# Branch convolution and attention product of a two-layer image kernel: two stages made one, joined inside SBUF

## The diff under test

The two stages become `branch_and_attend` (tiles ba_). `t` is gone: after each copy out of PSUM, ScalarE issues two transfers from `xt` (now four small buffers) to `tt`, laid out by channel on 128 partitions x 3 x 1024 positions for each pair of bands. Channels 128 to 191 of two ranges of positions share the third slice of 128 partitions, so a unit of 1024 positions is 128 x 3 x 512. Each of 16 units needs seven matmuls of 512 columns (`mix`) into one three-bank PSUM tile, then two additions and three statistics on VectorE (`finish`). `v` and `x` have one buffer each (`vt`, `xin`). The convolution has five PSUM banks in place of eight. The ranking is done in four steps of twelve columns, all in the first pairs of bands. The barrier between the stages falls away.

```diff
+            def move(n):
+                s, q = divmod(n, CQ)
+                act.wait_ge(evacuated, n + 1)
...
+                for b in range(2):
+                    src = xt[:, n % NXT, b * W:(b + 1) * W]
+                    if 16 * q < LO:
+                        dst = tt[16 * q:16 * q + 16, s % 2, b, :]
+                    else:
+                        at = HI * b + 16 * q - LO
+                        dst = tt[at:at + 16, s % 2, 2, :]
+                    act.dma_start(dst, src).then_inc(moved[n % NXT], 16)
...
-                for b in range(2):
-                    act.dma_start(t[s, b].rearrange("(q p) w -> p q w", p=128), xt[:, s % 2, :, b * W:(b + 1) * W]).then_inc(stored[s % 2], 16)
...
+            def load_unit(k):                      # SyncE
+                sp.wait_ge(mixed_v, k)
+                unit_load(vt, v_rows, k, v_loaded)
+                sp.wait_ge(added, k)
+                unit_load(xin, x, k, x_loaded)
...
+            for i in range(4, NB):
+                load_step(i)                       # waits for turn(i - 2)
...
+                if i >= 6:
+                    k = i - 6
+                    store_unit(k)                  # waits for added k + 1
+                    load_unit(k + 1)
+            for k in range(NB - 6, NK):
+                store_unit(k)
+                if k + 1 < NK:
+                    load_unit(k + 1)
...
+            def mix(k):                            # TensorE
+                pe.wait_ge(w_copied, 1)
+                pe.wait_ge(v_loaded, 48 * (k + 1))
+                wait(pe, summed, k)
+                for b in range(2):
+                    mm(pa[:, b, :], w_low[:, :], vt[:, b, :], start=True, stop=False, skip_group_check=True)
+                    mm(pa[:, b, :], w_into[:, b, :], vt[:, 2, :], start=False, stop=True, skip_group_check=True)
+                for b in range(2):
+                    mm(pa[:, 2, :], w_out[:, HI - HI * b:HI - HI * b + LO], vt[:, b, :], start=b == 0, stop=False, skip_group_check=True)
+                mm(pa[:, 2, :], w_pair[:, :], vt[:, 2, :], start=False, stop=True, skip_group_check=True).then_inc(mixed_v, 1)
             for s in range(NS):
+                if s > 1:
+                    mix(2 * s - 2)
                 for q in range(CQ):
+                    if s == 1 and q == CQ // 2:
+                        weights()
+                        mix(0)
+                    if s > 1 and q == CQ // 2:
+                        mix(2 * s - 1)
...
+            def finish(k):                         # VectorE
+                s, h = divmod(k, 2)
+                out = tt[:, s % 2, :, h * U:(h + 1) * U]
+                dve.wait_ge(mixed_v, k + 1)
...
+                nc.vector.tensor_tensor(out, pa[:, :, :], out, ALU.add).then_inc(summed, 1)
...
+                dve.wait_ge(x_loaded, 48 * (k + 1))
+                nc.vector.tensor_tensor(out, out, xin[:, :, :], ALU.add).then_inc(added, 1)
...
+                for tile in range(3):
+                    last = nc.vector.bn_stats(bn[:, tile, k, :], out[:, tile, :])
...
             for s in range(NS):                    # VectorE; for s >= 2 turn(2 * s) waits for product 12 * (s - 1)
                 turn(2 * s)
+                if s >= 2:
+                    finish(2 * s - 4)
                 turn(2 * s + 1)
+                if s == 1:
+                    attention()
+                    spread_weights()
+                if s >= 2:
+                    finish(2 * s - 3)
+            for k in range(NK - 4, NK):
+                finish(k)
```

More of the change, by code:

```diff
@@ L868, in branch_conv @@
     CQ = CPG // 4
-    NBANK = 8
+    NBANK = 5
+    NXT = 4
+    U = 512
+    NK = 2 * NS
     NW = W // S
     RP = HEADS * CPG // 2
-    RJ = CPG // NS
+    RJ = 12
+    NRANK = CPG // RJ
+    NG = gate_sums.shape[1]
+    FIRST, SECOND = slice(0, HI), slice(HI, 2 * HI)
     PAIRS = [(dx, r) for dx in range(3) for r in range(0, ROUT, 2)]
[L874 to L879, removed]
+    with Stage(nc, "ba") as st:
         wc = st.sb("wc", [128, CPG, 3, JJ, ROUT])
@@ L882, in branch_conv @@
         z = st.sb("z", [128, 2, CPG, 2, W + 2])
-        xt = st.sb("xt", [128, 2, CQ, 2 * W])
-        gx = xt[0:DY * KT, 0, 0:ROUT // 2, :].rearrange("p a (b n) -> p (a b) n", n=128)
+        xt = st.sb("xt", [128, NXT, 2 * W])
+        tt = st.sb("tt", [128, 2, 3, 2 * U])
+        vt = st.sb("vt", [128, 3, U])
+        xin = st.sb("xin", [128, 3, U])
+        mask = tt[0:DY * KT, 0, 0, :].rearrange("p (r n) -> p r n", n=128)
+        gx = tt[0:DY * KT, 0, 1, :].rearrange("p (r n) -> p r n", n=128)
@@ L886, in branch_conv @@
+        taps = tt[0:DY * KT, 0, 2, 0:3 * C].rearrange("p (c x) -> p c x", x=3)
+        fcr = tt[0:DY * KT, 0, 2, 576:576 + G3 + 1]
+        ext = tt[0:DY * KT, 0, 2, 592:592 + 4 * G3].rearrange("p (a g) -> p a g", a=4)
+        fcx = tt[0:DY * KT, 0, 2, 640:768]
+        a, rank = (tt[0:RP, 0, 2, at:at + 2 * CPG].rearrange("p (g k) -> p g k", g=2) for at in (768, 864))
         QUARTERED = (1, NB - 1)
         QC = CPG // 4
-        a = st.sb("a", [RP, 2, CPG])
-        gt = st.sb("gt", [RP, 2, 2, RJ, CPG])
@@ L890, in branch_conv, with table, heads @@
-        eq = st.sb("eq", [RP, 2, 2, RJ, CPG])
-        rank = st.sb("rank", [RP, 2, CPG])
+        def table(base):
+            return base.rearrange("p (g j k) -> p g j k", g=2, j=RJ)
+        gt = [table(row3(ten[0:RP])[:, 0:2 * RJ * CPG]) for ten in (vt, xin)]
+        eq = [table(tt[0:RP, 1, :, :].rearrange("p a t -> p (a t)")[:, h * 2 * RJ * CPG:(h + 1) * 2 * RJ * CPG]) for h in range(2)]
+        def heads(ten, at):
+            return row3(ten[0:CPG])[:, at:at + HEADS * CPG].rearrange("p (n k) -> p n k", n=HEADS)
@@ new lines, in branch_and_attend @@
+        a_s, e = heads(vt, 2 * RJ * CPG), heads(vt, 2 * RJ * CPG + HEADS * CPG)
+        rank_s = heads(xin, 2 * RJ * CPG)
+        mx = st.sb("mx", [CPG, HEADS])
+        sm = st.sb("sm", [CPG, HEADS])
+        gsum = row3(xin[0:1])[:, 1344:1344 + NG]
+        g1 = st.sb("g1", [1, 1])
+        ones = st.sb("ones", [1, CPG])
+        kk = st.sb("kk", [CPG, 1])
+        pj = tt[0:CPG, 1, 2, 2 * U - HEADS * C:2 * U].rearrange("p (h o) -> p h o", h=HEADS)
+        ep = row3(xin[0:CPG])[:, 0:5 * 128].rearrange("p (s k) -> p s k", s=5)
@@ L892, in branch_conv @@
+        w_low = st.sb("w_low", [128, LO])
+        w_into = st.sb("w_into", [128, 2, LO])
+        w_out = st.sb("w_out", [128, LO + HI])
+        w_pair = st.sb("w_pair", [128, 128])
+        gm = vt[:, 0, :].rearrange("p (s d c) -> p s d c", s=2, d=2)
+        bn = st.sb("bn", [128, 3, NK, 6])
+        mv = st.sb("mv", [128, 3, 2])
+        sq = st.sb("sq", [128, 3, 2])
+        avg = st.sb("avg", [128, 2, 2])
+        ss = st.sb("ss", [128, 2, 2])
+        pa = st.ps("pa", [128, 3, U])
         po = [st.ps(f"p{k}", [128, 4 * W]) for k in range(NBANK)]
@@ L900, in branch_conv @@
         stored = [st.sem(f"stored{h}") for h in range(2)]
-        product, added, turned = map(st.sem, ("product", "added", "turned"))
+        moved = [st.sem(f"moved{k}") for k in range(NXT)]
+        product, evacuated, turned = map(st.sem, ("product", "evacuated", "turned"))
+        s_loaded, rank_loaded, gm_loaded, s_step, chain, count_done, expd, laid, w_product, w_blank, w_copied = map(
+            st.sem, ("s_loaded", "rank_loaded", "gm_loaded", "s_step", "chain", "count_done", "expd", "laid", "w_product", "w_blank", "w_copied"))
+        v_loaded, x_loaded, mixed_v, summed, added, counted, last_step, avg_done, rooted, s_stored = map(
+            st.sem, ("v_loaded", "x_loaded", "mixed_v", "summed", "added", "counted", "last_step", "avg_done", "rooted", "s_stored"))
         block = st.block()
+        v_rows = image(d)[2 * C:3 * C]
         SP_PIECES = ((0, 0, 2, 0, G3), (1, 0, 4, 8, 4), (0, G3, 3, 0, G3), (1, 4, 5, 0, G3), (0, 2 * G3, 4, 0, 8))
@@ L918, in _ @@
             sp.dma_start(fcr[:, :], mixing).then_inc(wl, 16)
-            sp.dma_start(mask[:, :, :].rearrange("p r n -> p (r n)"), row_mask).then_inc(wl, 16)
-            sp.dma_start(taps[:, :, :].rearrange("p c x -> p (c x)"), branch_taps).then_inc(wl, 16)
+            sp.dma_start(tt[0:DY * KT, 0, 0, :], row_mask).then_inc(wl, 16)
+            sp.dma_start(tt[0:DY * KT, 0, 2, 0:3 * C], branch_taps).then_inc(wl, 16)
             sp.dma_start(a[:, :, :], attn_d.rearrange("(g p) k -> p g k", p=RP)).then_inc(al, 16)
[L922 to L926, removed]
@@ L927, in _, with load_step, unit_load @@
-            sp.wait_ge(ranked, NS)
+            def load_step(i):
+                for half in range(2):
+                    wait(sp, turned, 2 * (i - 2) + half + 1)
+                    load(sp, i, slice(half * NW // 2, (half + 1) * NW // 2), SP_PIECES if i else SP_PIECES + FIRST_PIECES,
+                         p_loaded[2 * (i % 2) + half])
+            def unit_load(dst, src, k, sem):
+                s, h = divmod(k, 2)
+                at = 2 * s * 2 * U + h * U
```

(191 more changed lines are left out.)

206 lines of the change are left out of this document (21 added, 185 removed).

## The computation

```python
# layer 0, after the two convolutions that give qkv (C = 192, HEADS = 4, cpg = 48)
f9 = jnp.einsum('bgnc,og->bonc', f_all, fc_w[:, :, 0, 0, 0]) + fc_b[None, :, None, None]
f_conv = f9.transpose(0, 3, 1, 2).reshape(b, 9 * cpg, h, w)
out_conv = _conv3d(f_conv[:, :, None], dep_w, groups=cpg, pad=1)[:, :, 0] + dep_b[None, :, None, None]
...
attn = jnp.where(ranks < dynamic_k, attn, -jnp.inf)
attn = jax.nn.softmax(attn, axis=-1)
out = jnp.einsum('bhcd,bhdn->bhcn', attn, v).reshape(b, c, h, w)
out = jnp.einsum('bchw,oc->bohw', out, proj_w[:, :, 0, 0, 0])
return out + out_conv
# the layers
x = x + _L0_conv_ref(_gn(x), ...)      # _gn: group norm over groups of 6 channels
x = x + _L1_conv_ref(_gn(x), ...)      # needs the mean and variance of the new x
```

## Baseline

| | before |
|---|---|
| time, median of 3 runs (lowest to highest) | 1916.16 us (1914.58 to 1917.65) |
| the profiled execution: time, span of its slowest core | 1911.31 us, 1909.6 us |
| granted TensorE clock over the span, eight cores | 0.860 to 0.868 |
| third stage, first instruction to last of VectorE | 908 to 1120 us of the span |
| fourth stage, after the barrier to the last of its statistics | 1138 to 1326 us of the span |
| PE, DVE, ACT, POOL busy, share of the whole span | 74%, 76%, 45%, 21% |
| HBM read, written | 216.96 MB, 126.49 MB |

### One profiled run, no edit

How to read it: one execution, slowest core, us unless ns; L and a number is a source line. 1 busy time by engine, 2 the same in 40 slices (tenths; PEclk the granted TensorE clock), 3 DMA queues, 4 the chain that set the end, 5 groups by cost and what they waited for, 6 DMA issues and landing times. The chain is left out here.

```text
span 1909.6 us, 24672 instructions; the slowest of 8 cores (1887.2 to 1909.6 us)
## 1 busy us (share of the span) xinstructions
PE 1421.9 (74%) x9196; PEld 1004.2 (53%) x9196; DVE 1457.4 (76%) x1584; ACT 852.9 (45%) x1845; POOL 409.5 (21%) x306
## 2 busy tenths in 40 slices
PE   0899999999489989988656768884766656227666
PEld 0555567777389989988533343221555444113322
DVE  5888944554399898895799954767777999687882
ACT  1688844444166546551545530000333566555552
POOL 1566611211000000000332200000543554400000
PEclk9999979999799999999578887887887787568888
DMA  9676637766777787685899959995423342344332
GB/s 304 179 208 204 195 91 182 178 172 174 200 197 216 200 208 202 180 230 136 193 263 262 253 140 271 297 306 163 135 59 135 127 135 99 124 162 137 132 115 66
DMA packets 254096, 345.09 MB, mean 181 GB/s; under 512 B 16788, under 2 KB 181849, under 8 KB 253845
## 3 DMA queue, kind: packets, MB, share of 16 engines
q1 hardware_dynamic: 153465, 245.38, 46.2%
q10 hardware_dynamic: 88320, 55.59, 10.0%
q0 software_dynamic: 12192, 42.54, 8.2%
HBM read 216.96 MB, written 126.49 MB: 180 GB/s over the span
## 5 line engine op out<-in xcount | busy, mean ns | idle before, releaser
L731 PE MATMUL dw_p<-dw_it,dw_tt 128*128 128x128 f32 x2688 | 313.6, 281 | 45.3 <-DVE dw_tt L630 25.4
L731 PEld LDWEIGHTS dw_p<-dw_it,dw_tt 128*128 128x128 f32 x2688 | 311.9, 197 | 47.4 <-issue 26.3
L232 POOL TENSOR_TENSOR np_xs<-np_xt,np_xs 128x1024 fp32r<-128x1024 f32 x64 | 167.6, 2624 | 285.5 <-ACT np_xs L354 178.3
L630 DVE TENSOR_TENSOR dw_tt<-dw_mask,dw_tw 128x6192 f32<-128x6192 f32 x28 | 184.7, 6601 | 23.8 <-DMA dw_tw<-in_turned_w 18.8
L1013 PE MATMUL bc_p<-bc_z,bc_wc 128*32 128x256 f32 x2304 | 140.9, 409 | 56.7 <-DVE bc_z L1072 47.6
L845 DVE SCALAR_TENSOR_TENSOR dw_vo<-dw_vi,dw_wv,dw_vo 128x1024 f32<-128x1024 f32 x128 | 163.2, 1283 | 3.2
L1072 DVE STREAM_TRANSPOSE bc_z<-bc_xp 128x1536 f32<-128x1536 f32 x56 | 157.4, 2905 | 7.9 <-DMA bc_xp<-d 7.9
L1208 PE MATMUL ap_p<-ap_vt,ap_pw 96*96 96x512 f32 x256 | 137.1, 700 | 30.1 <-DMA ap_xt<-in_x 30.1
L913 POOL DMA_DIRECT2D bc_xp<-d x80 | 43.5, 551 | 532.9 <-POOLq L51 405.3
L1013 PEld LDWEIGHTS bc_p<-bc_z,bc_wc 128*32 128x32 f32 x2304 | 78.7, 118 | 118.8 <-DVE bc_z L1072 50.5
L405 DVE BATCH_NORM_STATS2 np_bn<-np_xt 128x6 f32<-128x512 f32 x192 | 119.9, 678 | 25.8 <-DMA np_xt<-in_x_tiles 25.6
(11 more groups left out here) (402 smaller groups left out, 3248.2 us busy)
## 6 DMA issues: line engine op xcount, KB each, us to landing
np_xt<-in_x_tiles SPq DMA_DIRECT2D x64, 768.0 KB, 5.8
u<-np_ut SPq DMA_DIRECT2D x32, 1024.0 KB, 5.7
d<-dw_ot ACTq DMA_DIRECT2D x28, 1024.0 KB, 9.6
dw_it<-u SPq DMA_DIRECT2D x54, 512.0 KB, 7.4
bc_xp<-d SPq DMA_DIRECT2D x100, 144.0 KB, 6.3
bc_xp<-d POOLq DMA_DIRECT2D x48, 288.0 KB, 6.7
t<-bc_xt ACTq DMA_DIRECT2D x16, 768.0 KB, 6.9
ap_vt<-d SPq DMA_DIRECT2D x16, 768.0 KB, 21.1
```

The lines of the kernel that those rows point to most:

```text
L232: nc.gpsimd.tensor_tensor(xs[:, n % NS, 1, 0:3:2, :], tile_of(n)[:, 0:3:2, :], plain(xs[:, n % NS, 0, 0:3:2, :]), ALU.subtract).then_inc(l ...
L630: nc.vector.tensor_tensor(tt[:, n % NT, :, :].rearrange("p m (y i) -> p m y i", i=3), mask[:, :].rearrange("p (a y i) -> p a y i", a=1, i= ...
L731: last = mm(po[k % NBANK][:, c * W:(c + 1) * W], tt[:, n % NT, 3 * at + dx, 0:H], it[:, n % 2, at, dx:dx + W], start=dx == 0, stop=dx == 2 ...
```

## Expected

It took a loop of additions, store, load of v and products, meeting DMA near 38 us a pair, as the limit: 70 + 240 + 68 + 8 = 386 us for 418, 32 less, so 1884 us, range 1845 to 1930.

## Timing with the edit

Change in run time: +4.3%.

The changed kernel takes 2004.65 us (median of 10 runs) where the kernel before, run beside it, takes 1918.14 us: ratio 1.0434, 95% interval 1.0406 to 1.0463. It is slower by 4.3%, some 83 to 87 us. Some executions, here (up to 2061 us) and in the experiments (two of the four with v ahead of the store), ran slower, at a lower clock on one die or both, and are left out of every ratio. The profiled run has a span of 2003.3 us, granted clock 0.842 to 0.851.

The account below looks back on a forecast made before the run.

Parts of the forecast that it names:

- a loop: New limit of the joined stage: next unit's v loads only after the unit before is added; meets DMA near 38 us a pair.
- the way to the other side: Load of v held up behind bands, moves and stores: 24 us a unit, stage 458 us, time about 1956 us; slower 0.20 overall.
- some 19 us a unit: Joined stage, one unit: 3.7 us of additions, about 9 us for store and load, 6 us of products.
- 38 to 40 us a pair of bands: Joined stage: loop and DMA meet near 38 us a pair, taken as 40 because they disturb each other; six pairs 240 us.
- costs about the same: The move into the new layout has the store's bytes and pieces, so it was to cost about what the store did.
- The tail: End of the joined stage: four units left at 17 us each, 68 us.
- The start: Beginning of the joined stage: start and two pairs of bands without a unit, 70 us.
- The floor of transfers: DMA in the joined stage: 29.5 MB of bands and four times 12.6, 10 MB a pair, 37 us at 270 GB/s.
- no barrier: Between the two old stages: barrier and filling behind it removed, some 35 us from VectorE's last ranking to its first addition.
- VectorE's inline work: Additions and statistics in the joined stage: 1.85 us three times, 5.5 us a unit; a pair at least 33.5 us.
- the removal of `t`: Load of t in the old fourth stage falls away: 12.6 MB, or 41 us at 308 GB/s.
- VectorE would no longer be the limit: Joined stage: VectorE, 171.9 of 174 us busy in the old third stage, gives way to a loop as the limit.

Follow-up runs that it names:

- the ring open: Against the changed kernel, v loaded ahead of the store and each pair's twelfth move issued right after its copy: 1908.78 us, ratio 0.9992 to the kernel before.

## Afterwards

### Why the prediction was wrong

The forecast was 1884 us, 32 us faster, range 1845 to 1930; measured were 2004.65 us. It had named a loop from one unit's additions over store and load of v to the next unit's additions, and as the way to the other side that v would be held up; that case came to 24 us a unit and 1956 us, and a slower kernel was given one chance in five in all. (A unit is 1024 positions: v and x loaded, seven products, two additions, a store. A pair of bands gives two units, and twelve groups of convolution that are moved into their layout by transfers.)

**The main cause** of the 4.3% is a ring of waits, closed by the order of transfers on one queue. One unit's v could be loaded only into the one buffer, and its issue stood on the SP queue behind the additions and the store of the unit before; the products needed that v, and the next addition needed the products. Moving the issue of v ahead of the store, with the same buffers and bytes, took the kernel from 1992 us (its ratio of 1.0434 in the group of these runs) to 1919 us; issuing the late twelfth move at once as well took it to 1908.8 us, level with the kernel before (ratio 0.9992). Two runs that each left out 11.8 MB of reads separate position from bandwidth: without the reloads of x, outside the ring, 1989 us, no gain clear of noise; without the reloads of v, inside it, 1870 us, 121 us less.

**The step that failed** is the term "some 19 us a unit", and with it 38 to 40 us a pair of bands, and beside it the sentence that the move "costs about the same" as the store it replaced, which put its wait at nothing. The 19 us were put together as 3.7 us of additions, 9 us for store and load, 6 us of products. Measured:

- Additions 3.6 us: right.
- From the second addition to the first product 11.4 us (12.0 us in the next unit). Three stores and three loads take 4.8 us to issue one after the other, before any landing, and v landed 6.0 to 8.2 us after its issue in these two units. The Trainium skill, "DMA: Bandwidth & Descriptors", section "Anatomy of one DMA — SWDGE (gpsimd) path", fits one transfer as 2.0 us plus its bytes at 436 GB/s. For the 786 KB of v, taken as one transfer, that makes 3.8 us, an estimate from that page, for the GpSimd path. The landing measured here, on the SP queue beside band loads and moves, is well above it.
- Products 8.2 us for 6. The row of the kernel before gave 0.86 us a matmul in a stage where TensorE was at work for 23.5 of 30 us. Here it had been idle for 7 to 15 us before each unit, and the granted clock was 0.50, the lower of its two levels (1.2 GHz), in the first 3.6 us of both units looked at, then 0.95 and 0.98.
- The two units are 23.2 and 23.7 us, nearly the 24 us of the forecast's own slower case. What that case lacked too is a wait that was in no term: in every second unit the last move, issued only behind the next pair's first group, which made the addition 7.3 us late in the pair shown. Issued at once, it gave back 20 us (1972 for 1992), not all, since moves issued beside the band loads then landed up to 17.2 us after their issue, where the median of all moves was 6.4 us. The Trainium skill, "DMA: Bandwidth & Descriptors", section "Issuing engines are not separate DMA queues", says that transfers begun by different engines run on the same 16 DMA engines and interleave; the trace agrees in that these late moves, from ScalarE's queue, went out among band loads from SP and GpSimd.

Together a pair is 23.2 + 7.3 + 23.7 = 54.2 us for 40, which over the 5.5 pairs between the first addition and the twelfth is 78 us.

**The tail** was put at 17 us a unit. It took 23.2 us (92.8 us for four), 25 us more in all. With transfers at a share of 0.49 in the changed kernel, only latency was left there: with v ahead of the store and the last move at once the four take 52.5 us.

**The start** was put at 70 us before the first pair with a unit, so the first addition, one turned band later, 81 us into the stage. It came 99 us into it (915 to 1014 us), 18 us more. 10.7 us of this time is VectorE waiting at L1304 for the 192 x 192 weights, whose matmuls stand on TensorE behind six groups of convolution. With the 78 us and the 25 us of the tail that is 121 us; the stage was 116 us longer than forecast (502 us for 386), the few us between them lying in how the sum was cut.

**The floor of transfers** was put at 37 us a pair, 10 MB at 270 GB/s. Both factors were off. With the ring open a pair is 45.6 us at a share of 1.02 and 239 GB/s, which is 10.9 MB: the 0.9 MB are 3.4 us at the rate forecast, and the rate makes the other 5.2 us. The bytes were miscounted at the bands: not 29.5 MB over the stage but 38.3, the sum of the band loads listed in the trace of the kernel before (37440 KB), as each band of 8 rows is loaded with its two neighbour rows. The queues of the third stage before (908 to 1122 us), then of the kernel with v ahead of the store and the last move at once (1000 to 1252 us), show packets, MB and the share of 16 engines' time that the packets took; q10 is ScalarE's, q0 GpSimd's:

```profile
q1 hardware_dynamic: 13669, 19.74, 40.3%
q0 software_dynamic: 5632, 18.88, 36.1%
q10 hardware_dynamic: 21728, 11.01, 17.4%
```

```profile
q0 software_dynamic: 3520, 11.80, 20.1%
q10 hardware_dynamic: 18636, 8.49, 18.6%
```

In the stage before, q1 and q0 are nearly all bands, 38.6 MB, and q10 is the stores of `t`; in the second, q10 is the moves. A MB of the stores took 3.4 us of all 16 engines (0.174 x 214 / 11.01), a MB of the moves 5.5 us (0.186 x 252 / 8.49), while a MB of GpSimd's band loads went only from 4.1 to 4.3. So the move did not cost what the store had cost; over 5.5 pairs the difference is 3.3 us a pair, an estimate from these rows. Why a move takes longer is not shown.

That is also where the gain went that was right in itself (no load of `t`, no barrier): with v ahead of the store and the last move at once it is used up, and the kernel is at parity. That bytes count there is shown by leaving x's reloads out of that kernel, 19 us; that this is the whole of what holds it at 45.6 us is not shown, as 35 us had been expected. In it ScalarE waited 82 us in all for moves to land before it could reuse one of the four move buffers; what more buffers would give was not tried.

What held: VectorE's inline work (5.4 us a unit for 5.5), the removal of `t` (12.3 and 12.6 MB), and that VectorE would no longer be the limit.

### What to carry to other kernels

When stages are merged and a tile that had four buffers is left with one, write down the ring: everything from the last reader of that buffer to its next reader, queue positions and issue times included, and compare its length with the busiest engine; shares of busy time don't show which wait to remove, as here all fell below full while the time rose. A load whose buffer is free must be issued then, ahead of stores that wait for later work on the same in-order queue (73 us here), and a software-pipelined "handle the previous one" must be flushed where a wait of another engine hangs on the last one. Test a suspected wait by leaving out the same bytes inside it and outside it. Count bytes from the list of transfers, not from the size of the image (38.3 MB of bands here, and not 29.5).

### What the runs showed of the hardware that was not expected

The granted TensorE clock falls within single gaps and takes part in the ring. Windows of the changed kernel: the idle stretch, the first half of a unit's products, the second half:

```profile
1106.30:1113.30 7.00, 0.00 (x0) 0.00 (x0) 6.81 (x3) 3.17 (x4) 2.58 (x5) 0.81 1.01 221
1113.30:1116.90 3.60, 3.57 (x5) 1.53 (x6) 3.60 (x2) 0.00 (x0) 0.14 (x1) 0.50 1.10 205
1117.00:1121.50 4.50, 4.50 (x11) 1.74 (x9) 0.21 (x1) 0.00 (x0) 0.00 (x0) 0.95 1.02 247
```

With v loaded once, a unit whose products follow the convolution directly starts at speed; TensorE's timeline there, the first matmul of two units:

```profile
1104.34 1.12 PE L1146 MATMUL ba_pa<-ba_vt,ba_w_low 128*128 128x512 f32 x2
...
1123.68 1.95 PE L1146 MATMUL ba_pa<-ba_vt,ba_w_low 128*128 128x512 f32 x2 [5.15 <-DVE ba_tt L1318]
```

The first takes 1.12 us and all seven 6.2 us (to 1110.55); the second, after 5.15 us of idle time, takes 1.95 us and all seven 7.9 us (to 1131.55). So a late load costs its own lateness and about 2 us of slower products behind it.
